# Attention in a four-layer stack: loads with the head's dims outermost, out-projections inside the attention, bias by GpSimd, maxima and scores one to one

## What was changed

The copies of a head's parts are now ordered dim first (8 x 3 rows instead of 3 x 8) in all three attentions; q lies in DRAM by halves of 512 queries, so each group takes six loads of q and three of k. "a" gets a function of its own. There a score unit fills one bank (38 units a group as there are 38 maxima), maxima and scores have three banks each, the maxima run about one group ahead of the scores after 20 at the start, the diagonal is cleared by GpSimd after the exponential instead of a mask matmul, and GpSimd splits the maxima. In "a" and "ga" three of four out-projections run inside the loop over groups; the bias of "a" is added by GpSimd.

```diff
+def load_queries(sp, scratch, n, rows_of, half, sem):
+    for i in range(Split.PARTS):
+        q = scratch[0][i, n // GPB, half, n % GPB * GROUP * HD:(n % GPB + 1) * GROUP * HD, :]
+        q = q.rearrange("(d h) t -> d (h t)", h=GROUP).unsqueeze(1).broadcast_to([HD, Split.PARTS, GROUP * CH])
+        sp.dma_start(rows_of(i), q).then_inc(sem, 16)
+def load_keys(sp, k, rows_of, sem):
+    for i in range(Split.PARTS):
+        sp.dma_start(rows_of(i), k).then_inc(sem, 16)
...
-                for i in range(PARTS):
-                    q = scratch[0][i].rearrange("b r t -> (b r) t")[n * (G * HD):(n + 1) * (G * HD), :].rearrange("(d h) t -> d (h t)", h=G)
-                    sp.dma_start(at(qs, i), q.unsqueeze(0).broadcast_to([PARTS, HD, G * T])).then_inc(stack_in[slot], 16)
-                    k = scratch[1].rearrange("p b (g d h) t -> p d (b g) (h t)", d=HD, h=G)
...
+                k = scratch[1].rearrange("p b (g d h) t -> d p (b g) (h t)", d=HD, h=G)[:, :, n, :]
...
# attend_guarded_stage, the first attention
+    SLOTS = 3
+    MAX_BANK = (3, 4, 5)
+    PROJECT = {(GPB, KPH): (0, 1), (GPB, 2 * KPH + 1): (1, 0), (GROUPS - 1, 2 * KPH + 1): (2, 0)}
+    FIRST, LEAD = 20, 38
+    per = (UNITS + 2) / UNITS
+    for j in range(GROUPS * UNITS):
+        steady = (j + LEAD) * per + 1
+        early = FIRST + ((A_UNITS + LEAD) * per + 1 - FIRST) * j / A_UNITS
+        ahead.append(min(ITEMS, int(early if j < A_UNITS else steady)))
...
+            def mask_probs(n, b):      # GpSimd
+                g.wait_ge(probs_ready, n * UNITS + first_unit[b + 1])
+                part = probs[:, (n * BLOCKS + b) % PROBS, :, 0:P]
+                g.affine_select(part, part, pattern=[[0, G], [1, P]], compare_op=ALU.is_ge, fill=0.0, base=0, channel_multiplier=-1).then_inc(masked, 1)
+            g.wait_ge(bias_ready, 1)
+            for c in range(NC):
+                g.tensor_tensor(out[:, tiles, :], out[:, tiles, :], bias[:, :].unsqueeze(1).broadcast_to([P, TPC, D]), ALU.add).then_inc(bias_added, 1)
...
+            for n in range(GROUPS):    # TensorE
+                for b in range(BLOCKS):
+                    for u in range(first_unit[b], first_unit[b + 1]):
+                        for i in items_before(n, u):
+                            item(i)
+                        scores(n, u)
...
+                    if (n, b) in PROJECT:
+                        c, half = PROJECT[n, b]
+                        pe.wait_ge(o_ready, 2 * (n - half) + half + 1)
+                        project_turn(c, O_BANK[half])
+                    if (n, b - 1) in PROJECT:
+                        c, half = PROJECT[n, b - 1]
+                        project(c, O_BANK[half])
...
-                    if masks_now:
-                        ins = pe.matmul(s[:, off:off + P], mask("ident"), mask("past_query"), start=False, stop=end, skip_group_check=True)
...
-                    if b_out is not None:
-                        pe.matmul(dst, b_out[0], b_out[1], start=True, stop=False)
...
-        scratch = [nc.dram_tensor(f"scratch_{n}", (Split.PARTS, NB, P, T), BF16, kind="Internal").ap() for n in "qk"]
+        scratch = [nc.dram_tensor("scratch_q", (Split.PARTS, NB, HALVES, P, CH), BF16, kind="Internal").ap(),
+                   nc.dram_tensor("scratch_k", (Split.PARTS, NB, P, T), BF16, kind="Internal").ap()]
```

More of the change, by code:

```diff
@@ L1248, in attend_causal_stage @@
     LAG = 2
-    SLOTS = 2 if guard else 3
+    SLOTS = 3
+    MAX_BANK = (3, 4, 5)
     O_BANK = (6, 7)
-    MAX_BANK = (4, 5)
+    CHAIN = G * KPH
+    blocks = causal_blocks()
+    BLOCKS = len(blocks)
+    units = []
+    first_unit = []
+    for b, (half, kt, at, wide, diagonal) in enumerate(blocks):
+        first_unit.append(len(units))
+        n = heads_of(wide)
+        units += [(b, h0, n) for h0 in range(0, G, n)]
+    UNITS = len(units)
+    first_unit.append(UNITS)
+    DIAGONALS = sum(d for *_, d in blocks)
@@ new lines, in attend_guarded_stage @@
+    diagonals_before = [sum(d for *_, d in blocks[:b + 1]) for b in range(BLOCKS)]
+    LAST_OF_HALF = [KPH - 1, BLOCKS - 1]
+    PROJECT = {(GPB, KPH): (0, 1), (GPB, 2 * KPH + 1): (1, 0), (GROUPS - 1, 2 * KPH + 1): (2, 0)}
+    COPY_A, TURN_A, NORM_A = KPH + 1, KPH + 3, KPH + 3
+    COPY_B, TURN_B, NORM_B = 1, 3, 3
+    of_half = [[], []]
+    for qt in range(KT):
+        for lo in range(0, (qt + 1) * P, CH):
+            hi = min(lo + CH, (qt + 1) * P)
+            n = heads_of(hi - lo)
+            of_half[qt // KPH] += [(qt, lo, hi, h0, n) for h0 in range(0, G, n)]
@@ new lines, in attend_guarded_stage @@
+    TURN_LAG = 3
+    items = []
+    last_max, turn_item = {}, {}
+    for n in range(GROUPS):
+        for half in range(HALVES):
+            for i, unit in enumerate(of_half[half]):
+                if i == TURN_LAG and (n or half):
+                    earlier = (n, 0) if half else (n - 1, 1)
+                    turn_item[earlier] = len(items)
+                    items.append(("turn",) + earlier)
+                last_max[n, half] = len(items)
+                items.append(("max", n, unit))
@@ new lines, in attend_guarded_stage, with items_before @@
+    turn_item[GROUPS - 1, 1] = len(items)
+    items.append(("turn", GROUPS - 1, 1))
+    ITEMS = len(items)
+    FIRST, LEAD = 20, 38
+    A_UNITS = first_unit[KPH]
+    per = (UNITS + 2) / UNITS
+    ahead = []
+    for j in range(GROUPS * UNITS):
+        steady = (j + LEAD) * per + 1
+        early = FIRST + ((A_UNITS + LEAD) * per + 1 - FIRST) * j / A_UNITS
+        ahead.append(min(ITEMS, int(early if j < A_UNITS else steady)))
+    def items_before(n, u):
+        j = n * UNITS + u
+        return range(ahead[j - 1] if j else 0, ahead[j])
@@ L1253, in attend_causal_stage @@
+def attend_causal_stage(core, masks, masks_in, v_all, scratch, w_out, w_out_in, out, tag):
+    nc = core.nc
+    PARTS = Split.PARTS
+    ROWS = PARTS ** 2 * HD
+    G = GROUP
+    RING = 3
+    STACK = (HALVES + 1) * PARTS * 16
+    PROBS = 4
+    LAG = 2
+    SLOTS = 3
+    O_BANK = (6, 7)
     blocks = causal_blocks()
@@ L1265, in attend_causal_stage @@
     LAST_OF_HALF = [KPH - 1, BLOCKS - 1]
+    PROJECT = {(GPB, KPH): (0, 1), (GPB, 2 * KPH + 1): (1, 0), (GROUPS - 1, 2 * KPH + 1): (2, 0)}
     COPY_A, TURN_A, NORM_A = KPH + 1, KPH + 3, KPH + 3
     COPY_B, TURN_B, NORM_B = 1, 3, 3
[L1269 to L1280, removed]
     with ExitStack() as ctx:
-        qs = core.sb(ctx, tag + "qs", [KROWS, RING, G, T], BF16)
-        ks = core.sb(ctx, tag + "ks", [KROWS, RING, VH, T], BF16)
-        vslot = core.sb(ctx, tag + "vslot", [P, 2, KT, VH, 32])
+        qs = core.sb(ctx, tag + "qs", [ROWS, RING, HALVES, G, CH], BF16)
+        ks = core.sb(ctx, tag + "ks", [ROWS, RING, T], BF16)
+        vslot = core.sb(ctx, tag + "vslot", [P, 2, KT, 32])
         probs = core.sb(ctx, tag + "probs", [P, PROBS, G, CH])
@@ L1347, in load @@
                 batch, head, slot = n // GPB, n % GPB, n % RING
-                def at(tile, i):
-                    return tile[i * PARTS * HD:(i + 1) * PARTS * HD, slot, :, :].rearrange("r h t -> r (h t)")
-                for i in range(PARTS):
-                    q = scratch[0][i].rearrange("b r t -> (b r) t")[n * (G * HD):(n + 1) * (G * HD), :].rearrange("(d h) t -> d (h t)", h=G)
-                    sp.dma_start(at(qs, i), q.unsqueeze(0).broadcast_to([PARTS, HD, G * T])).then_inc(stack_in[slot], 16)
-                    k = scratch[1].rearrange("p b (g d h) t -> p d (b g) (h t)", d=HD, h=G)
[L1356 to L1368, removed]
-                load(n)
[L1370 to L1377, removed]
+                for half in range(HALVES):
+                    load_queries(sp, scratch, n, lambda i: qs[part_rows(i), slot, half, :, :].rearrange("r h t -> r (h t)"), half, stack_in[slot])
+                k = scratch[1].rearrange("p b (g d h) t -> d p (b g) (h t)", d=HD, h=G)[:, :, batch, head * T:(head + 1) * T]
+                load_keys(sp, k, lambda i: ks[part_rows(i), slot, :], stack_in[slot])
+            for n in range(GROUPS):
+                if n >= RING:
+                    sp.wait_ge(score_pe, (n - RING + 1) * UNITS)
+                load(n)
         @block.gpsimd
@@ L1381, in _ @@
             s = Steps(g, set_up)
-            s.chain(g.memset(vslot[:, :, :, :, :], 0.0))
-            s.chain(g.memset(vslot[:, :, :, :, HD:HD + 1], 1.0))
+            s.chain(g.memset(vslot[:, :, :, :], 0.0))
+            s.chain(g.memset(vslot[:, :, :, HD:HD + 1], 1.0))
             for n in range(GROUPS):
@@ L1386, in _ @@
                     g.wait_ge(pv_pe, (n - 1) * BLOCKS)
-                a = n % GPB * VH * HD
-                src = v_all[:, n // GPB * KT:(n // GPB + 1) * KT, a:a + VH * HD].rearrange("p k (h d) -> p k h d", d=HD)
-                g.tensor_copy(vslot[:, n % 2, :, :, 0:HD], src).then_inc(vslot_ready, 1)
+                a = n % GPB * HD
+                src = v_all[:, n // GPB * KT:(n // GPB + 1) * KT, a:a + HD]
```

(134 more changed lines are left out.)

382 lines of the change are left out of this document (310 added, 72 removed).

## What the kernel has to compute

```python
q, k, v = x @ Wq.T + bq, x @ Wk.T + bk, x @ Wv.T + bv      # 2 x 1024 x 128
q, k = rope(q), rope(k)                                    # per head of 8 dims
scores = einsum('bhqd,bhkd->bhqk', q, k) / sqrt(8) + causal
x = x + softmax(scores) @ v @ Wo.T + bo
...
# last layer: q and k normed, 4 heads of keys and values for 16 of queries
x = x + sdpa(q, k, v, causal) @ g_wo                       # "ga", global
x = x + sdpa(q, k, v, causal and i - j < 32) @ l_wo        # "la", local band
```

## Where the time went without the edit

| | |
|---|---|
| median of 3 runs | 2243.6 us (2243.53 to 2262.2) |
| the profiled execution | 2272.53 us, span 2270.7 us |
| granted TensorE clock, mean | 0.874 |
| TensorE matmul busy | 1872.5 us (82%) |
| VectorE busy | 1036.5 us (46%) |
| ScalarE busy | 762.6 us (34%) |
| GpSimd busy | 158.6 us (7%) |
| DMA queue q1 | 44384 packets, 69.94 MB |

### One profiled run, no edit

The page is one execution under the profiler, slowest core; times in us unless marked ns, Lnnn a source line. Parts: engine busy times, 40 slices in busy tenths (PEclk is TensorE's granted clock), DMA queues, the critical chain, the costliest instruction groups (busy, mean ns, idle before and its releaser), DMA issues. The chain is left out here.

```text
span 2270.7 us, 27033 instructions
## 1 busy us (share of the span) xinstructions
PE 1872.5 (82%) x9294; PEld 997.4 (44%) x9295; DVE 1036.5 (46%) x2415; ACT 762.6 (34%) x1102; POOL 158.6 (7%) x245
## 2 busy tenths in 40 slices
PE   7687976499999899799679988996669963988998
PEld 2325653143343555444344445554423332555554
DVE  5743338467763333400450044445723355664444
ACT  5351312045555123222131211111368843531111
POOL 0103020000000111200100010001000010010000
PEclk9797987589999699899889979998679985579999
DMA  3413111200100211000000000000011001100000
GB/s 88 143 38 135 35 32 42 78 22 25 41 23 1 117 37 36 11 0 0 0 1 0 0 11 11 17 14 7 27 61 40 14 9 58 74 11 8 17 14 29
DMA packets 46563, 75.41 MB, mean 33 GB/s; under 512 B 6019, under 2 KB 35971, under 8 KB 44039
## 3 DMA queue, kind: packets, MB, share of 16 engines
q1 hardware_dynamic: 44384, 69.94, 9.2%
q0 software_dynamic: 2048, 4.20, 0.6%
q10 hardware_dynamic: 39, 0.07, 0.0%
HBM read 53.09 MB, written 14.61 MB: 30 GB/s over the span
## 5 line engine op out<-in xcount | busy, mean ns | idle before, releaser
L898 PE MATMUL psum<-f_h,w 128*128 128x512 f32 (+1 forms) x512 | 223.4, 594 | 8.6 <-ACT f_h L869 6.2
L1560 DVE TENSOR_REDUCE a_most<-psum 128x1 f32<-128x512 f32 (+3 forms) x304 | 189.5, 660 | 89.0 <-PE psum L1412 75.3
L1532 ACT ACTIVATE a_probs<-psum 128x1024 f32<-128x1024 f32 (+2 forms) x160 | 143.5, 937 | 181.6 <-PE psum L1439 132.8
L2065 ACT ACTIVATE t_silu<-psum 128x512 f32<-128x512 f32 x136 | 81.0, 597 | 344.9 <-PE psum L2131 320.8
L2253 DVE TENSOR_TENSOR t_prod<-t_silu,psum 128x512 f32<-128x512 f32 x128 | 88.1, 688 | 220.9 <-PE psum L2133 220.9
L2142 PEld LDWEIGHTS psum<-t_slot,t_hid 128*128 128x128 f32 x1088 | 145.0, 196 | 55.7 <-issue 34.4
L2142 PE MATMUL psum<-t_slot,t_hid 128*128 128x128 f32 x1088 | 149.0, 281 | 13.5 <-DVE t_hid L2257 7.4
L1409 PE MATMUL psum<-a_ks,a_qs 72*128 72x512 bf16 (+3 forms) x384 | 123.9, 358 | 42.3 <-DMA a_ks<-scratch_k 27.2
L898 PEld LDWEIGHTS psum<-f_h,w 128*128 128x128 f32 x512 | 96.0, 190 | 131.7 <-issue 118.9
L1532 ACT ACTIVATE ga_probs<-psum 128x1024 f32<-128x1024 f32 (+2 forms) x160 | 138.0, 952 | 35.3 <-PE psum L1436 35.3
L2131 PE MATMUL psum<-xnT,t_slot 128*128 128x512 f32 x256 | 134.1, 606 | 15.4 <-PE psum L2142 15.4
(11 more groups left out here) (356 smaller groups left out, 2987.2 us busy)
## 6 DMA issues: line engine op xcount, KB each, us to landing
m_experts<-experts_dram SPq DMA_DIRECT2D x14, 768.0 KB, 10.6
t_slot<-experts_dram SPq DMA_DIRECT2D x34, 192.0 KB, 2.4
c_halves<-xnT SPq DMA_DIRECT2D x48, 128.0 KB, 2.3
a_qs<-scratch_q SPq DMA_DIRECT2D x24, 192.0 KB
a_ks<-scratch_k SPq DMA_DIRECT2D x24, 192.0 KB
ga_qs<-scratch_q SPq DMA_DIRECT2D x24, 192.0 KB
la_qs<-scratch_q SPq DMA_DIRECT2D x24, 192.0 KB
m_rows<-sorted_x SPq DMA_DIRECT2D x46, 64.0 KB, 1.9
```

Of the source, the lines that this page charges most:

```text
L898: ins = pe.matmul(core.psum[:, HID[n % 2], :], w(name, i * HT + j), src, start=(i == 0), stop=(i == HT - 1))
L1532: act.activation(probs[:, (n * BLOCKS + b) % PROBS, h0:h0 + heads, 0:wide], src, ACT.Exp, scale=SCALE).then_inc(probs_ready, 1)
L1560: v.tensor_reduce(most[:, h0:h0 + heads, at], src, AX.X, ALU.max).then_inc(max_read, 1)
L2065: act.activation(silu[:, buf, :], core.psum[:, bank, :], ACT.Silu).then_inc(silu_ready, 1)
```

## Measured

Run time went down by 4.3%.

The changed kernel takes 2163.43 us (median of 4 runs, 2139.56 to 2180.99) against 2249.62 us (2243.53 to 2262.2) for the kernel before: a ratio of 0.957, with a 95% interval of 0.9516 to 0.9624. The ratio goes by the fast runs and leaves out the longest one of the changed kernel, 2180.99 us. The median lies 19 us under the predicted 2182 and inside the range.

The account below looks back on a forecast made before the run. The prediction took TensorE to bound the first attention's steady part. Its terms of 22, 12, 24 and 18 us sum to 76, less 14 given back: 62 us saved, to 2182 us, range 2145 to 2222.

Parts of the forecast that it names:

- The steady part: First attention's groups: 2 us each for mask matmuls plus half of 2.8 us idle time, seven groups, 24 us saved.
- The start: First attention's opening: VectorE's maxima still set the pace, but first scores and some group 1 maxima hide there, 12 us.
- Loads: Ahead of three attentions: eight engines in place of three shorten transfers, saving 10, about 6 and 6 us, 22 together.
- Out-projections: After the last group: 16 us shrink to one projection's chain, saving 10 us, some 8 in the global attention, 18 together.
- The give-back: 14 us taken off the savings for projections' waits inside the loop, GpSimd's part in the chain and the clock.
- The strongest way to a slower kernel: First attention: GpSimd's diagonal clearing exceeds about 4 us, 64 diagonals stall TensorE 1.5 to 2 us each, ending at 2295 us.

## Afterwards

### Why the prediction was right, and where its terms were not

The main cause: the change took matmuls and waits off TensorE in the first attention, which TensorE bounds, and made that stage 70.5 us shorter (359.9 to 289.4). Of these, 28.3 lie in its loop over groups (from the first score to the last heads' output), 19.7 in the out-projection behind the loop, 18.1 between its first matmul and its first score, and 4.4 ahead of the first matmul. The largest single part is the third PSUM bank for the maxima: with two banks and all else changed, the stage took 331.9 us, 42.5 more. Some 4.2 of the 28.3 are a fall of the clock in the one trace of before; the same code took 279.4 us there in place of 283.6 with only the order of its loads changed. The forecast was a saving of 62 us, to 2182; the medians differ by 86, and the ratio of 0.957 stands for 84 to 109 us of 2250. The direction and the bounding engine were forecast rightly. That the sum came out near is in part luck, as its terms missed both ways and one had the wrong cause.

- **The steady part.** The forecast was 24 us: 2 us a group for the mask matmuls and half of 2.8 us of idle time, in seven groups. A group went from 35.71 us to 30.15, 5.56 less; here a size was off, not the mechanism. TensorE is now busy 29.92 of 30 us. With the mask matmuls put back the period grew by 1.57 us and the stage by 12.0 us. The idle time did not halve, it went to almost nothing: with two PSUM banks for the maxima in place of three the period was 34.7 us, and with three banks and the old order of the maxima it was 31.97. So the third bank is the larger part of the gain and one maximum to one score the smaller; they are not additive, for with two banks the new order is worth nearly nothing. The loop as a whole gave 28.3 us and not seven times 5.56: six whole periods gave 29.9, after some 3.3 for out-projections that now run in one of them, the stretch to group 0's first output grew by 4.3, as 18 of that group's 38 maxima now come behind the first score (with the old order of the maxima it is 26.6 us long, not 33.8), and the last stretch shrank by 2.7. That score units now fill one bank, and that GpSimd splits the maxima, was never undone alone; what they are worth is not shown.
- **The start.** The forecast was 12 us, with VectorE's maxima still setting the pace and the first scores between them. The time between the first matmul and the first score fell by 18.1 (33.8 to 15.7). With only the loads' order changed in the kernel before it stayed at 33.8. With everything changed but the old order of the maxima, all 38 of group 0 first, it was 23.4. So the order of the maxima is 7.7 of it; the other 10.4 come with the rest of the change, as three banks and the maxima's rows being sent by halves, and were not taken apart. And it needs the fast loads: with the old order of the loads put back it was 30.8, as the first maxima's rows stand in one queue behind three slots of loads, and TensorE waits 19.1 us for them in place of 4.0. The prediction did not see the queue.
- **Loads.** The forecast was 22 us ahead of the first matmuls of the three attentions; they gave 4.4, 4.3 and 4.9, 13.6 in all. The step that failed is that the time shrinks as three to eight engines: the DMA share went from 0.18 to 0.44, a little short of eight sixteenths, but the rate only from 67 to 111 and 127 GB/s. That q is now loaded in smaller pieces is not the reason: with only the order changed in the kernel before, the share was 0.47 at 112 GB/s. The Trainium skill, in the page DMA: Bandwidth & Descriptors, section "Why a DMA increments its semaphore by 16 and not by 1", says that a DMA runs on the largest number of engines up to 16 that divides the slowest dimension of both sides; for 3 against 24 rows that is three, for 8 against 24 it is eight. The shares in the traces agree with it; that more engines are each slower is what the rates of the traces show. Yet the loads' order is worth 21.6 us in the first attention as it now is, since the start depends on it.
- **Out-projections.** The forecast was 18 us for running three of four inside the loop, 10 here and 8 in the global attention; this is where the mechanism was wrong. It also took the old tail for 16 us, from a stretch that ends at 751 us, where the tail runs from 738.3 to 761.6, 23.3 us. The tail of the first attention did shrink to 3.6 us, but with all projections put back after the last group it is only 7.3, the stage is 1.9 us shorter than with them inside, and the kernel takes 2154.04 us against 2163.43 with overlapping spreads. In the global attention, which has no bias, the tail went from 7.4 to 4.4 us and the loop grew by 4.5. The long tail went with the bias matmuls: put back, they made it 22.6 us. A pair of bias and projection holds TensorE 0.83 us at full clock and 1.45 at the lower level, 16 projections alone 3.9 us. The prediction gave the move of the bias to GpSimd no term of its own, so it is luck that its total of 18 lies near the 19.7 that the tail lost.
- **The give-back.** The forecast took off 14 us for projections' waits inside the loop, GpSimd's part in the chain and the clock; of it, 4 us in each of the two loops were found. GpSimd clears a diagonal in 0.64 us, 64 times:

```profile
514.25 0.64 POOL L1428 TENSOR_SCALAR_AFFINE_SELECT a_probs<-a_probs 128x512 f32<-128x512 f32 x1 [1.90 <-ACT a_probs L1580]
```

TensorE's matmuls waited for it 0.2 us in all and its weight loads 2.2. The strongest way to a slower kernel was that it takes over 4 us a piece.

Not settled: 70.5 us, 2.8 in the global attention and 4.9 of the local one's loads are 78, some 8 less than the medians' difference, and 4.2 of the 78 are the clock. The clock of unchanged stages moves by more than that from run to run, and I did not separate it.

### What to carry to other kernels

Where two engines pass tiles through PSUM in a ring, count banks before order: a third bank took a group from 34.7 to 30.15 us, the better interleaving from 31.97 to 30.15. Before moving a tail into a loop, ask what in it is work that need not be done there at all: removing 16 bias matmuls gave some 15 us, moving three of four projections none. And a small transfer that a chain waits for does not belong behind bulk loads in the same queue: TensorE waited 19.1 us for one of 4 KB.

### What the runs showed of the hardware

- The granted clock fell from 1.00 to 0.50, the level of 1.2 GHz, while TensorE was busy 8.00 of 8 us with float32 matmuls of a one-row bias alternating with 128-row projections; the 16 projections without the bias ran at 1.00, but for 3.9 us only. In a later stage of mostly float32 matmuls of 128 rows, without such partners, the clock stayed at 1.00 while TensorE was busy 46.97 of 50 us. So the one-row matmuls are the likely reason and not the proven one. The Trainium skill, in the page TensorE: Matmul & The Clock Gate, section "Part 1: The HAM clock gate (the "warmup" mystery)", has the clock set by how busy TensorE has been. By busy time as the trace shows it, this tail does not agree.
- Loads at a DMA share of 0.43 to 0.44, seven to eight of sixteen engines, moved 111 to 127 GB/s, where loads at 0.18 to 0.19, three of sixteen, moved 64 to 76: less than in proportion.
- In the kernel before, the clock came back some 7 us after the first matmul of the global attention. With only the order of the loads changed it came back about 30 us after it, and that stretch of the stage took 10.3 us more with the same matmuls.
